# Expert layer of an attention and mixture kernel: order of the first looped tile's loads, the slots' turns, relus and weight loads

**Trace summary.** One profiled execution on the slowest core, in us unless ns is written; L12 is line 12 of the kernel. 1 busy time (PEld: TensorE's weight loads), 2 busy tenths in 40 slices (PEclk: granted clock), 3 DMA queues, 4 the chain that ended last, 5 costly groups with the idle time before them and its releaser, 6 DMA issues.

```text
span 237.1 us, 11051 instructions
## 1 busy us (share of the span) xinstructions
PE 206.3 (87%) x4113; PEld 169.4 (71%) x4113; DVE 144.3 (61%) x520; ACT 138.3 (58%) x383; POOL 112.3 (47%) x208
## 2 busy tenths in 40 slices
PE   7879999999999999969998949992999999999910
PEld 3446668767778667857777739992889999999900
DVE  7945448786767856839888824762276666663230
ACT  2634567765567557735557216661577878788600
POOL 6575034751644427760665630637145445455161
PEclk9988999999999999999999997999799999999965
DMA  3231130033302331133010165544112121210000
GB/s 100 59 96 44 48 95 3 9 88 91 89 18 80 94 102 48 57 102 105 15 38 16 41 205 138 189 124 137 37 46 56 44 56 44 56 33 15 14 10 13
DMA packets 19162, 15.76 MB, mean 66 GB/s; under 512 B 2526, under 2 KB 15752, under 8 KB 19120
## 3 DMA queue, kind: packets, MB, share of 16 engines
q1 hardware_dynamic: 17712, 12.79, 19.3%
q0 software_dynamic: 1120, 2.25, 2.9%
q10 hardware_dynamic: 288, 0.13, 0.2%
HBM read 12.38 MB, written 2.80 MB: 64 GB/s over the span
## 4 chain that ended last, share of the span: by engine, by line
PE 71%; issue 7%; DVE 6%; SPq 5%; ACT 4%; DMA 2%; POOL 1%; DVEq 1%; ACTq 0%; POOLq 0%
PE bS L1508 10%; PE bT L1451 8%; PE bL L1648 4%; PE bS L1394 4%; PE bS L1419 4%; PE bL L1642 4%; PE bV L1466 4%; PE bJ L1370 4%; PE bL L1558 2%; SPq L353 2%; PE bV L1474 2%; PE bS L1433 2%; PE bS L1401 2%; PE bS L1666 2%; PE bJ L1327 2%
## 5 line engine op out<-in xcount | busy, mean ns | idle before, releaser
L778 ACT COPY PTs<-bT 128x512 f32<-128x512 f32 (+3 forms) x48 | 25.9, 539 | 18.8 <-PE bT L1451 18.8
L1451 PE MATMUL bT<-ident,Pr 128*128 128x128 f32 x168 | 27.6, 281 | 0.4 <-issue 0.3
L587 POOL TENSOR_SCALAR rstd<-mv 128x1 f32<-128x1 f32 x16 | 3.8, 236 | 43.4 <-DVE mv L1010 43.4
L1451 PEld LDWEIGHTS bT<-ident,Pr 128*128 128x128 f32 x168 | 19.9, 143 | 5.8 <-issue 4.6
L603 POOL DMA_INDIRECT groups<-x,pos x16 | 16.6, 1039 | 14.4 <-DVE pos L1060 11.1
L765 ACT ACTIVATE Pr<-bS 128x512 f32<-128x512 f32 x32 | 20.0, 626 | 2.8 <-PE bS L1433 2.8
L965 DVE TENSOR_REDUCE mx<-bS 128x8 bf16<-128x512 f32 x32 | 21.4, 677 | 0.0
L654 POOL DMA_INDIRECT out<-yo,idx x12 | 12.6, 1050 | 14.0 <-DVE yo L1201 12.3
L970 DVE TENSOR_REDUCE mx<-bS 128x8 bf16<-128x128 f32 (+3 forms) x16 | 7.8, 491 | 18.6 <-issue 12.8
L1236 DVE TENSOR_SCALAR hb<-bS,b1c 128x128 f32<-128x128 f32 x44 | 12.4, 345 | 9.4 <-PE bS L1508 7.7
L741 ACT COPY Vx<-bJ 64x256 f32<-64x256 f32 x32 | 12.0, 374 | 10.1 <-PE bJ L1370 9.9
(11 more groups left out here) (305 smaller groups left out, 555.5 us busy)
## 6 DMA issues: line engine op xcount, KB each, us to landing
w_s<-in_L_ffn_W SPq DMA_DIRECT2D x18, 256.0 KB
w1f<-in_L_ffn_W SPq DMA_DIRECT2D x10, 256.0 KB, 2.8
xrow<-groups SPq DMA_DIRECT2D x16, 64.5 KB, 1.9
x_tok<-in_L_attn_x SPq DMA_DIRECT2D x4, 256.0 KB, 3.7
xs<-groups SPq DMA_DIRECT2D x12, 64.0 KB
groups<-padrows SPq DMA_DIRECT2D x1, 516.0 KB, 5.7
b2r<-in_L_ffn_b SPq DMA_DIRECT2D x1, 512.0 KB, 3.7
groups<-x,pos POOLq DMA_INDIRECT x16, 2.6
```

The costliest lines, as they stand in the source:

```text
L778: nc.scalar.copy(PTs[:, j, 0:m, :], bT[:, 0:m * P].rearrange("p (c q) -> p c q", c=m)).then_inc(turned_out, 1)
L1451: last = nc.tensor.transpose(bT[:, c * P:(c + 1) * P], Pr[:, t % 2, j, c * P:(c + 1) * P], ident[:])
```

**Starting point.**

| what | value |
|---|---|
| time, median of 3 (lowest to highest) | 236.78 us (236.78 to 238.12) |
| the profiled execution's own time | 239.08 us |
| its span in the profile | 237.1 us |
| mean granted TensorE clock | 0.958 |
| PE, PEld busy | 206.3 us (87%), 169.4 us (71%) |
| DVE, ACT, POOL busy | 144.3 us (61%), 138.3 us (58%), 112.3 us (47%) |
| chain that ended last | PE 71%, issue 7%, DVE 6%, SPq 5%, ACT 4%, DMA 2% |

**Task.**

```python
def attn(x):                       # x: (4, 512, 128) f32, 16 heads of 8; 8 latent heads
    Q, K, V = split(x @ wq), split(x @ wk), split(x @ wv)
    local = local_window_attn(Q, K, V)                 # window of 32 keys back
    GQ = split(x @ wgq)                                # (4, 8, 512, 8)
    GK, GV = pool64(x @ wgk), pool64(x @ wgv)          # 64 latents, mean of 8 rows each
    rem = softmax(mask(GQ @ GK.T / sqrt(8))) @ GV @ r_out_w
    return (sigmoid(Q . gate_local_w) * local + sigmoid(Q . gate_remote_w) * rem) @ w_out

def ffn(x):                        # E = 8 experts, D = 128, F = 512, 2048 rows
    h = mod(int32(x[:, 0] + x[:, 1]), 8)               # a row's experts: h and (h + 1) % 8
    sel = stack([h, mod(h + 1, 8)])
    for e in range(8):
        w = any(sel == e) / 2
        acc += w * (relu(x @ W1[e] + b1[e]) @ W2[e] + b2[e])
    return acc

x = layernorm(x + attn(x))
x = layernorm(x + ffn(x))
```

**Change tried.** SyncE loads all entries of a table row at once, issues W1 and the tile of the first loop round ahead of the slots' loads, W2 behind them, and the slots' rows behind its loop. The slots' turns and their copies move behind the loop, with other banks; the first pass waits for the first turn alone. In the loop, up's products go to two banks and relus start at half of them; VectorE's first round stands outside its loop and its order is altered. The group weights (`w1_s`, `w2_s`) start one token tile sooner, the slots' shares are made later, and GpSimd's tail is reordered. `columns(0)` moves behind the output projection.

```diff
--- before.py
+++ after.py
@@ -202,9 +202,9 @@
         rT, rM, aT, wO = (bL[:, i * P:(i + 1) * P] for i in range(4))
 
 
-        bA, bB, bX, bY = bS[0][:, 0:512], bS[0][:, 512:1024], bS[1][:, 0:512], bV
+        bA, bB, bX, bY, bA2, bB2 = bS[0][:, 0:512], bS[0][:, 512:1024], bS[1][:, 0:512], bV, bJ, bT
         slot_sum = [bS[1][:, 512:1024], bV, bT]
-        slot_turn = [bJ, bT, bS[1][:, 512:1024]]
+        slot_turn = [bV, bT, bJ]
         slot_back = [bJ, bL, bJ]
         slot_hidden = [(ha, bA), (hb, bB), (hc, bX)]
 
@@ -260,8 +260,10 @@
         b1c_ok = sem("b1c_ok")
         share_ok = sem("share_ok")
         b2q_in = sem("b2q_in")
-        first_in = sem("first_in")
+        first_in = [sem(f"first_in{j}") for j in range(4)]
         half_down = sem("half_down")
+        up_a_half = sem("up_a_half")
+        up_b_half = sem("up_b_half")
         w2a_ok = sem("w2a_ok")
         w2b_ok = sem("w2b_ok")
         xb_ok = sem("xb_ok")
@@ -366,10 +368,21 @@
             eng.reg_mov(kept_expert, load_table(eng, table[:, 0, :], [1], table_ok, E - 1)[0])
             return kept_expert
 
+        def load_row(eng, row, ready, most):
+            eng.wait_ge(ready, 1)
+            return list(nc.values_load_multi_w_load_instructions(
+                row, engines=[eng.engine], min_val=0, max_val=most,
+                skip_runtime_bounds_check_because="the table holds experts and rows of a group's own part only")[1])
+
         def load_next(eng, k):
             at = entry_of(k)
-            return eng.value_load(table[0:1, bass.ds(at, 1), 2:3].rearrange("a n c -> a (n c)"),
-                                  min_val=0, max_val=E - 1)
+            return load_row(eng, table[0:1, bass.ds(at, 1), 2:3].rearrange("a n c -> a (n c)"), table_ok, E - 1)[0]
+
+        def load_last1(eng):
+            return load_table(eng, bound_table, [1], table_ok, LAST - 1, FULL + 1)[0]
+
+        def load_all_experts(eng):
+            return load_row(eng, experts1, full_ok, E - 1)
 
         def groups_of(t):
             return range(t * GT, min((t + 1) * GT, E))
@@ -409,8 +422,8 @@
                 if t == NB - 2:
                     sp.dma_start(b2r[:].rearrange("p e d -> p (e d)"),
                                  b2.rearrange("e d -> (e d)").partition_broadcast(P)).then_inc(b2_in, 16)
-                if t >= T - E - 4:
-                    e = t - (T - E - 4)
+                if t >= T - E - 5:
+                    e = t - (T - E - 5)
                     if e <= E:
                         sp.dma_start(w1_s[:, e, :], W1[e % E]).then_inc(f_in, 16)
                         sp.dma_start(w2_s[:, e, :, :], W2[e % E].rearrange("(c p) d -> p c d", p=P)).then_inc(f_in, 16)
@@ -422,19 +435,15 @@
                     sp.dma_start(w1f[:, j % WR, s, :].unsqueeze(1),
                                  W1[bass.ds((experts[j] + s) % E, 1)].rearrange("e p f -> p e f")).then_inc(w1f_in[j % WR], 16)
 
-            rows, experts = [], []
+            experts = load_all_experts(sp)
+            load_full_weights(0)
+            rows = load_row(sp, rows1, full_ok, E * SEG - P)
+            sp.wait_ge(scattered, 16 * EARLY)
             for j in range(FULL):
-                rows += load_table(sp, rows1, [j], full_ok, E * SEG - P)
-                if j == 0:
-                    experts += load_table(sp, experts1, [j], full_ok, E - 1)
-                    load_full_weights(j)
-                    sp.wait_ge(scattered, 16 * EARLY)
                 sp.dma_start(xrow[:, j * XW:(j + 1) * XW], seg[bass.ds(rows[j], P), :]).then_inc(full_in[j], 16)
                 if 1 <= j + 1 < WR:
-                    experts += load_table(sp, experts1, [j + 1], full_ok, E - 1)
                     load_full_weights(j + 1)
             for j in range(WR, FULL):
-                experts += load_table(sp, experts1, [j], full_ok, E - 1)
                 load_full_weights(j)
 
             sp.sem_inc(tile_in, 16 * FULL)
@@ -446,23 +455,33 @@
                 sp.dma_start(xs[:], seg[bass.ds(row, P), 0:D]).then_inc(tile_in, 16)
                 sp.dma_start(xrow[:, bass.ds(k * XW, XW)], seg[bass.ds(row, P), :]).then_inc(kept, 16)
 
-            tail = load_table(sp, tail_table, range(E), tails_ok, E * SEG - TS)
+            e = load_row(sp, table[:, 0, 1:2], table_ok, E - 1)[0]
+
+            def first_w1(s, to):
+                sp.dma_start(to[:].unsqueeze(1),
+                             W1[bass.ds((e + s) % E, 1)].rearrange("e p f -> p e f")).then_inc(first_in[s], 16)
+
+            def first_w2(s, to):
+                sp.dma_start(to[:].rearrange("p (c d) -> p c d", c=FC),
+                             W2[bass.ds((e + s) % E, 1)].rearrange("e (c p) d -> p (e c) d", p=P)).then_inc(
+                                 first_in[2 + s], 16)
+
+            first_w1(0, w1a)
+            first_w1(1, w1b)
+            row = load_row(sp, table[:, 0, 0:1], table_ok, E * SEG - P)[0]
+            sp.wait_ge(scattered_late, 16 * KT_)
+            load_tile(FULL, row)
+            first_w2(0, w2a)
+            first_w2(1, w2b)
+            tail = load_row(sp, tail_table[:], tails_ok, E * SEG - TS)
             last = load_bound(sp)
-            e = load_table(sp, table[:, 0, :], [1], table_ok, E - 1)[0]
-            for s, w1_to, w2_to in ((0, w1a, w2a), (1, w1b, w2b)):
-                a = (e + s) % E
-                sp.dma_start(w1_to[:].unsqueeze(1),
-                             W1[bass.ds(a, 1)].rearrange("e p f -> p e f")).then_inc(first_in, 16)
-                sp.dma_start(w2_to[:].rearrange("p (c d) -> p c d", c=FC),
-                             W2[bass.ds(a, 1)].rearrange("e (c p) d -> p (e c) d", p=P)).then_inc(first_in, 16)
-            sp.wait_ge(scattered_late, 16 * KT_)
+            with sp.Fori(FULL + 1, last) as k:
+                at = entry_of(k)
+                load_tile(k, load_row(sp, table[0:1, bass.ds(at, 1), 0:1].rearrange("a n c -> a (n c)"),
+                                      table_ok, E * SEG - P)[0])
             for g in range(E):
                 h = (g % GT) * TS
                 sp.dma_start(xt[h:h + TS, g // GT, :], seg[bass.ds(tail[g], TS), :]).then_inc(tail_in[g // GT], 16)
-            with sp.Fori(FULL, last) as k:
-                at = entry_of(k)
-                load_tile(k, sp.value_load(table[0:1, bass.ds(at, 1), 0:1].rearrange("a n c -> a (n c)"),
-                                           min_val=0, max_val=E * SEG - P))
             sp.wait_ge(xT_up, last)
             sp.dma_start(xs[:], seg[(E - 1) * SEG:(E - 1) * SEG + P, 0:D]).then_inc(tile_in, 16)
 
@@ -610,7 +629,6 @@
             latent_counts()
             expand_gk(0)
             routing_constants()
-            slot_shares()
             for t in range(T + 3):
                 b, k = divmod(t, KT_)
                 if t == T:
@@ -622,6 +640,7 @@
                 if b + 1 < NB and k == 2:
                     expand_gk(b + 1)
                 if t == KT_:
+                    slot_shares()
                     pool.wait_ge(pj_free, pj[("B", 0)] + 1)
                     nc.gpsimd.tensor_copy(b1c[:, E * FC:], b1c[:, 0:FC]).then_inc(b1c_ok, 1)
                     pool.wait_ge(b2_in, 16)
@@ -690,10 +709,11 @@
                     rows_out, bass.IndirectOffsetOnAxis(ap=xt[0:n, t, D:XW].bitcast(U32), axis=0), yot[0:n, t, :], None,
                     bounds_check=T * P - 1, oob_is_err=False).then_inc(tail_stored, 16)
 
+            pool.wait_ge(tail_bn2, 1)
+            pool.wait_ge(out_in, last * 16)
             tail_deviation(0)
-            pool.wait_ge(out_in, last * 16)
+            tail_store(0)
             tail_deviation(1)
-            tail_store(0)
             tail_deviation(2)
             tail_store(1)
             tail_store(2)
@@ -812,7 +832,9 @@
                     for s in (w1a_ok, w1b_ok, w2a_ok, w2b_ok):
                         act.sem_inc(s, FULL + 1)
                     act.sem_inc(half_down, FULL)
-                    experts = load_table(act, experts1, [0, 1], full_ok, E - 1)
+                    act.sem_inc(up_a_half, FULL)
+                    act.sem_inc(up_b_half, FULL)
+                    experts = load_all_experts(act)
                 if 1 <= t <= T:
                     turned_copy(t - 1, 2)
                 if t < T:
@@ -838,37 +860,34 @@
                 if j + 1 < FULL:
                     columns_copy(j + 1)
                     relus(hb, bB, j, up_b, bias_of(experts[j] + 1), FC)
-                    if j + 2 < FULL:
-                        experts += load_table(act, experts1, [j + 2], full_ok, E - 1)
                     relus(ha, bA, j + 1, up_a, bias_of(experts[j + 1]), FC)
                     act.wait_ge(down, j + 1)
                     nc.scalar.copy(fsum[:, j, :], bY[:, 0:D]).then_inc(f_out, 1)
             relus(hb, bB, HEAD, up_b, bias_of(experts[HEAD] + 1), FC // 2)
             columns_copy(FULL)
             relus(hb, bB, HEAD, up_b, bias_of(experts[HEAD] + 1), FC, FC // 2)
-            for t in range(TT):
```

(104 more changed lines are left out.)

**Effect.** Change in run time: -3.5%.

| | before | changed |
|---|---|---|
| median | 237.54 us (10 runs) | 228.54 us (10 runs) |
| lowest to highest | 234.59 to 239.5 us | 227.0 to 230.53 us |
| profiled execution: time, span | 239.08, 237.1 us | 228.47, 226.7 us |
| its mean granted clock | 0.958 | 0.984 |
| PE, PEld busy | 206.3, 169.4 us | 201.2, 164.8 us |

The ratio is 0.965, with a 95% interval of 0.9603 to 0.9696: about 8.3 us less. Ratios here leave out executions over 1.5% above the fastest of their kernel, so they need not be the ratio of two medians. The profiled execution of the kernel before was slower than its median by 1.5 us, so the two profiles differ by 10.4 us, more than the times do.

What follows compares the result with a forecast made beforehand. TensorE was taken to bound the kernel where the change acts, except in one gap. Terms -4.3 - 1.2 - 0.5 + 0.6 + 0.4 - 0.7 - 1.0 = -6.7 us gave 230.0 us, range 228.0 to 232.4.

Steps and rivals of the forecast that it cites:

- The gap, -4.3 us: Last unrolled tile: TensorE's 4.29 us stop for the first looped tile's rows goes entirely, as xs lands by about 158.5.
- The clock, -1.2 us behind the gap: Behind the gap TensorE ran at a lower clock; up with w1a and down's last matmuls give back some 1.2 us.
- The unrolled part's earlier start, -0.7 us: Unrolled part starts some 0.7 us earlier, since columns(0) no longer holds register loads behind it.
- VectorE's residual as the next limit, +0.4 us: First looped round: VectorE's residual and register loads of the last unrolled tile make TensorE wait about 0.9 us, before 0.5.
- The loop, nothing: Looped rounds: TensorE is busy 37.3 of 38 us, so earlier relus and second banks bring nothing countable.
- The slots' turns, -0.5 + 0.6: The slots' turns leave the place ahead of the loop (-0.5) and return behind it, ahead of the first pass (+0.6).
- the tail, -1.0 us: Tail: the first store no longer stands between the second and third deviation; an estimated 1.0 us off.
- The rival: Slots' rows behind SyncE's loop and new orders stretch eleven rounds by over 0.6 us each: 239.5 us; slower by over 1% 0.02.

**Why the prediction was right, and where its sum was not.**

The prediction gave 230.0 us in a range of 228.0 to 232.4; measured were 228.54. The place of the largest gain and its cause were right and the total near. The parts were less so: two gains that the sum put at nothing, and others that it made too small, took the place of losses that it left out. That the total came near is in part luck.

**The main cause.** The largest single gain is the one predicted: TensorE had waited 4.29 us for the rows of the first looped tile, whose transfer stood late in SyncE's queue. In the changed kernel it waits 0, and from the last first-half `down` of the unrolled part to the first looped `up` it takes 2.76 instead of 7.98 us, 5.2 of the 10.4 us by which the two profiles differ. SyncE used to issue that transfer 8.6 us after its table was written, now 2.9 us after. But it is not the whole of the 8.3 us. With the new order of SyncE's transfers alone the old kernel took 236.4 us, 1.6 less (ratio 0.9932, interval 0.9884 to 0.998); with the old order alone put back, the changed kernel took 230.84 us, 2.1 more, or 2.5 by the ratios. The rest is spread: in the profiles 1.3 us until the last attention tile, 2.05 us from there to the first expert `down`, 0.4 us in the unrolled tiles and 1.7 us in the rounds of the loop. How the times divide among the parts stays open: the three other parts that were put back one by one cost 0.7 to 2.0 us each, none clear of noise.

**The gap, -4.3 us.** Right at its place, too large for the whole. The third looped round now waits for a store (it takes 5.22 us in one profile and 4.45 in a second, where it was 4.24), because GpSimd's stores of the unrolled tiles are still under way when the looped tiles begin sooner. With the old order put back into the changed kernel that round took 4.03 us. The prediction looked for the next limit in the first round only. Two of its readings were wrong. It gave 150.5 us as the time at which the table with the tile's row was written; that was the slots' table, and the right one came at 154.55 us. And it counted sixteen register loads ahead of the transfer, where the chain shows eleven. The eight of the slots were no part of the delay: loaded at once, they left the time unchanged (ratio 1.0, wait 3.83 us), because the next load waits for VectorE's table anyhow.

**The clock, -1.2 us behind the gap.** Near at its place: some 0.7 us in the first looped `up` (1.68 us until its second half began, now 0.96) and 0.2 in the `down` ahead of it. But it was looked for at this place only. The granted clock of the profiles at 12 to 20, 137 to 145 and 158 to 170 us was 0.79, 0.82 and 0.86 before, and 1.00 in all three after. Over the executions that enter the ratios its mean was 0.960 before (37 executions) and 0.981 after (14). Within the kernels tried, an execution was longer by 0.9 us (standard error 0.17) for every 0.01 of mean clock less, so some 1.8 us of the gain go with the clock; this is a correlation, not a part switched alone, and the 1.8 us lie within the gains of the other paragraphs. The mean clock differs between executions of one program, 0.951 to 0.971 for the kernel before. The Trainium skill, "TensorE: Matmul & The Clock Gate", Part 1: The HAM clock gate, says that the same kernel shows a different number of slow matmuls from run to run; these means agree with it.

**The unrolled part's earlier start, -0.7 us.** Mis-sized. From att's last turn to the first `down` it was 2.05 us (6.12 to 4.07): 1.1 of them in the first `up`, which took 3.15 us with the clock down and takes 2.02, and 0.9 in the rest. Put alone into the old kernel, the loading of registers at once and the later turn of the first tile gave a ratio of 0.9942, 1.4 us. With TensorE's part of it taken out of the changed kernel the time was 0.7 to 0.9 us longer by the medians, which its interval doesn't separate from nothing.

**VectorE's residual as the next limit, +0.4 us.** It came to nothing. TensorE's wait for the second relus of the first round is 0.46 us, where it was 0.55. The round takes 5.22 instead of 5.80 us, but the 0.7 us of the clock in its `up` are more than that difference.

**The loop, nothing.** This is the step that failed. The prediction reasoned that TensorE was busy for 37.3 of 38 us and so nothing was left to win. But ahead of each of ten rounds there is a gap of 0.2 us, which the waits of the weight loads show as "issue", 2.4 us in all; the profile models the ends of matmuls, and so the busy share covers a part of it. In the changed kernel the gap is there five times (1.0 us), and a round takes 3.80 us on average, where it took 4.02. With up's products put back into one bank for each half and the relus started behind the whole of up, it took 3.94, so 0.14 of the 0.22 us belong to these two together. By what way they act is not shown. The thought was that the earlier relus release TensorE's last matmuls in time for the branch of the loop to pass while matmuls are queued; but with the relus late again the gap was counted ahead of two rounds of ten and not of all, and the time was lost in and behind the last matmuls.

**The slots' turns, -0.5 + 0.6, and the tail, -1.0 us.** The gain of the tail is there: from the second slots' turn back (225.33 before, 215.78 after) to the last store 6.16 us before and 5.28 after. But from the loop's end to that turn it takes 12.44 instead of 11.36 us, since the turns and two of three bias products now stand between passes. Behind the loop the changed kernel is 0.2 us slower, where 0.4 less was counted.

**The start** was not in the sum, and holds 1.3 us in the profiles until the last attention tile. The clock of the kernel before fell near 15.5 us; the matmul that the changed kernel runs at 22.81 us, it ran at 24.46. That holds in every profile: 24.42 to 24.49 us in five kernels built on the one before, 22.81 to 22.91 in six built on the changed one. So neither the new order of loads nor the registers at once, put into the old kernel, won this part. With the slots' shares and the weights' start put back, the changed kernel took 0.9 to 1.1 us more by the medians, not clear of noise, and its clock stayed at 1.00 there. What makes the clock fall in the old kernel stays open.

**The rival** of the prediction, that the slots' rows behind SyncE's loop would stretch the rounds, did not come: they were issued and landed without a wait of TensorE for them.

**What to carry to other kernels.**

Look for the transfer that a waiting engine names, and walk its queue back to the last thing that had to be waited for: only what stands behind that point delays it, and only that is worth moving. Price a closed gap by an undo as well as by the trace. Here the place won 5.2 us by the trace; the old order of the transfers brought back 3.1 of them there and 2.1 us in the time, and 0.2 to 0.9 us of the difference lay in stores that had become late two rounds on. A loop whose engine is "busy" for 98% can still hide a gap per round; count the issue waits of the weight loads over all rounds. And compare the traces from their first microseconds on: 1.65 us of difference stood there, in a part that the change was not meant for.

**What the runs showed of the hardware.**

- SyncE's single register loads from a table in SBUF took 0.42 us each with their parts (0.27 and 0.15), about 0.55 us from one to the next. Several in one go took 1.35 us for the first row of five, 0.56 us for the second and 0.54 us for the slots' eight (changed kernel).
- The start of the profile is not the same for two kernels that do the same work there: the clock fell between 14.3 and 15.5 us in five of five profiles of one family and in none of six of the other. In three of the five TensorE's matmuls until then begin within 0.05 us of those of the six from 11.2 us on; in the two where the old kernel loads its experts' registers at once they begin 0.5 us later.
- Idle time of TensorE ahead of the first `up` does not decide alone about its clock. With waits of 0.95 and 0.72 us it took 3.55 us, but with one of 1.04 us, in the kernel with the order alone, 2.02; with none above 0.63 us it took 2.02 us in six profiles and 3.58 in one.
